# Filler products on TensorE, sums taken over by accumulating transfers, and context rows asked for earlier, in a sequence-alignment and channel-mix kernel

## The edit

TensorE gets products whose result nobody reads (`busy`: 512 columns, bf16): 24 at the start, 18 ahead of and 14 behind each `row_counts`, 22 behind each early unit, 8 and 14 around the first transposes of the channel-mix. VectorE's 96 additions of the early tiles go: ScalarE copies each tile from PSUM to a stage in SBUF (`take_early`), in turn with the six parts of the next unit's matrices, and GpSimd's queue starts two accumulating transfers a unit (4 tiles, 1 MB each) from the stages to `acc`. The next unit's context rows are asked for ahead of the unit's accumulating transfers. The column numbers `iota1` are made earlier, as the filler reads them.

```diff
+        filler = iota1[:, 0:C // 2].bitcast(BF16)
+        estage = [etmp[:, :, :], part(reg_b, 27584, 4 * C, "p (n c) -> p n c", n=4)]
+        early_added = [sem("early_added0"), sem("early_added1")]
 # GpSimd
-            for u in range(EARLY + 2):
-                load_parts(u)
+            load_parts(0)
+            load_parts(1)
+            for u in range(EARLY):
+                if u >= 1:
+                    load_parts(u + 1)
+                tile = JT * UNITS[u][1]
+                for h in range(2):
+                    if u < B:
+                        pool.wait_ge(x_again[tile // GT + h], 16)
+                    pool.wait_ge(early_taken, JT * u + 4 * h + 4)
+                    if u:
+                        pool.wait_ge(early_added[h], 16 * u)
+                    pool.dma_start(acc[:, tile + 4 * h:tile + 4 * h + 4], estage[h],
+                                   accum_op=ALU.add).then_inc(early_added[h], 16)
+            load_parts(EARLY + 1)
 # ScalarE
+            def take_early(u, m):
+                q = JT * u + m
+                if u and m % 4 == 0:
+                    act.wait_ge(early_added[m // 4], 16 * u)
+                act.wait_ge(early_in_psum, q + 1)
+                act.activation(estage[m // 4][:, m % 4], ps[EBANK[m % 4]][:, :], ACT.Copy).then_inc(early_taken, 1)
...
                     if u % B < B - 1 and u:
                         act.wait_ge(early_in_psum, JT * u)
-                    if u % B < B - 1:
-                        for step in range(3 * UC):
-                            path_part(u + 1, step // 3, step % 3)
+                    for m in range(JT):
+                        take_early(u, m)
+                        if u % B < B - 1 and m < 3 * UC:
+                            path_part(u + 1, m // 3, m % 3)
 # TensorE
+            def busy(n, bank):
+                for _ in range(n):
+                    pe.matmul(ps[bank][:, :], identw[:, :], filler, start=True, stop=True)
...
             pe.wait_ge(const_ready, 1)
+            busy(24, 7)
             turn_level(0)
...
                 if k in STAGE_BLOCK:
+                    busy(18, 5)
                     row_counts(STAGE_BLOCK.index(k))
+                    busy(14, 5)
                 if k in UNIT_AT:
                     early_expand(UNIT_AT[k])
+                    busy(22, 5)
...
             expand(1)
+            busy(8, 5)
             transposes(0)
+            busy(14, 5)
 # VectorE
-            def add_early(u, m):
-                tile = JT * UNITS[u][1] + m
-                if u < B:
-                    dve.wait_ge(x_again[tile // GT], 16)
-                else:
-                    dve.wait_ge(early_taken, JT * (u - B) + m + 1)
-                dve.wait_ge(early_in_psum, JT * u + m + 1)
-                dve.tensor_tensor(acc[:, tile], acc[:, tile], ps[EBANK[m % 4]][:, :], ALU.add).then_inc(early_taken, 1)
-
             for t in reversed(range(NT)):
                 k, i = t // TB, NT - 1 - t
-                if k + 2 in UNIT_AT and t % 4 == 0 and t % TB >= TB // 2:
-                    add_early(UNIT_AT[k + 2], (TB - 4 - t % TB) // 4)
...
-            for m in range(JT):
-                add_early(EARLY - 1, m)
...
                 if g == 0:
-                    dve.wait_ge(early_taken, JT * EARLY)
+                    for h in range(2):
+                        dve.wait_ge(early_added[h], 16 * EARLY)
```

More of the change, by code:

```diff
@@ L439, in _ @@
                                      base=0, pattern=[[-1, P]], channel_multiplier=1))
+            after(pool.iota(iota1[:, :], pattern=[[1, N]], base=1, channel_multiplier=0,
+                            allow_small_or_imprecise_dtypes=True))
             after(pool.memset(tiny[:, :], 1e-34))
@@ L470, in _ @@
                 after(pool.memset(nbsel[SEG * b:SEG * b + SEG, b:b + 1], -1.0))
-            after(pool.iota(iota1[:, :], pattern=[[1, N]], base=1, channel_multiplier=0,
-                            allow_small_or_imprecise_dtypes=True))
             after(pool.memset(padm[:, :], UP))
```

## The program it belongs to

```python
def align_one(small, large):                 # small = ctx[b], large = layernorm(x)[b]
    D = pairwise_euclidean(small, large)     # 1024 x 1024
    R = D[i, j] + min(R[i-1, j], R[i, j-1], R[i-1, j-1])
    i_idx, j_idx, valid = backtrack(R)       # from the last corner to the first
    return zeros(T_large, d).at[j_idx].add(small[i_idx] * valid)

x = x + align(ctx, layernorm(x))
h = layernorm(x);  h_prev = h shifted by one row
r = sigmoid((mu_r*h + (1-mu_r)*h_prev) @ W_r.T)
k = (mu_k*h + (1-mu_k)*h_prev) @ W_k.T
x = x + r * (square(relu(k)) @ W_v.T)
```

## Where the time went without the edit

| what | us |
|---|---|
| time, median of 3 (lowest to highest) | 1507.14 (1506.21 to 1507.62) |
| the profiled execution's own time, and its span | 1504.2, span 1502.1 |
| VectorE busy (share of the span) | 1325.6 (88%) |
| TensorE busy, mean granted clock | 1010.0 (67%), 0.784 |
| backward half, first step to last counts | about 706 to 1160 |
| row counts of the first three stages turned into matrices from | 841.59, 951.29, 1062.01 |

### One profiled run, no edit

The page is one execution under the profiler, slowest core; times in us unless marked ns, Lnnn a source line. Parts: engine busy times, 40 slices in busy tenths (PEclk is TensorE's granted clock), DMA queues, the critical chain, the costliest instruction groups (busy, mean ns, idle before and its releaser), DMA issues.

```text
span 1502.1 us, 20360 instructions
## 1 busy us (share of the span) xinstructions
PE 1010.0 (67%) x4152; PEld 675.2 (45%) x4152; DVE 1325.6 (88%) x9709; ACT 548.7 (37%) x830; POOL 160.3 (11%) x167
## 2 busy tenths in 40 slices
PE   4779899846633433330232677678677699999998
PEld 3663333313211112320111444445444588888887
DVE  6689999999999999999999899799796588787673
ACT  4445454334223332110111441440540255555553
POOL 4000000000000000000000000000000234343342
PEclk9889999977767666555555677676677799999999
DMA  8337554556468886472111112112112001010001
GB/s 295 48 43 137 135 134 92 114 80 127 87 155 228 224 244 134 64 218 98 32 32 33 49 49 81 58 61 72 54 45 62 5 29 57 29 56 27 17 29 43
DMA packets 195645, 134.44 MB, mean 89 GB/s; under 512 B 148768, under 2 KB 153888, under 8 KB 195520
## 3 DMA queue, kind: packets, MB, share of 16 engines
q1 hardware_dynamic: 171728, 73.61, 23.8%
q10 hardware_dynamic: 19200, 42.21, 8.4%
q0 software_dynamic: 4592, 17.32, 3.8%
HBM read 80.84 MB, written 52.28 MB: 89 GB/s over the span
## 4 chain that ended last, share of the span: by engine, by line
DVE 65%; PE 25%; ACT 4%; issue 3%; DMA 2%; SPq 0%; POOL 0%; ACTq 0%; POOLq 0%; DVEq 0%
DVE rrow L1091 18%; PE ps L969 16%; DVE reg_b L1139 10%; DVE rrow L1087 10%; DVE reg_b L1143 9%; DVE reg_b L1095 4%; DVE reg_b L1099 4%; DVE mrow L1084 4%; DVE reg_a L1122 3%; PE ps L929 2%; PE ps L951 2%; PE ps L917 1%; PE ps L802 1%; PE ps L828 1%; PE ps L961 1%
## 5 line engine op out<-in xcount | busy, mean ns | idle before, releaser
L1139 DVE TENSOR_TENSOR_SCAN reg_b<-reg_b 128x33 fp8e4<-128x33 bf16 x1120 | 324.5, 290 | 1.8
L1091 DVE TENSOR_TENSOR_SCAN rrow<-mrow,rrow,reg_b 128x33 f32<-128x33 f32 x1120 | 320.0, 286 | 0.0
L839 PE MATMUL ps<-reg_a,reg_b 128*128 128x512 f32 x448 | 212.2, 617 | 16.4 <-ACT reg_b L594 15.6
L1084 DVE TENSOR_TENSOR mrow<-rrow 128x32 f32<-128x32 f32 x1120 | 215.8, 193 | 0.6
L929 PE MATMUL ps<-reg_b,identb 128*128 128x128 f16 (+1 forms) x576 | 129.8, 399 | 123.1 <-ACT reg_b L701 77.7
L917 PE MATMUL ps<-slot 128*128 128x512 f32 x384 | 141.1, 539 | 70.7 <-DVE reg_a L1122 45.8
L1143 DVE STREAM_SHUFFLE reg_b<-reg_b 128x1 bf16<-128x1 bf16 x1120 | 169.4, 151 | 0.1
L1087 DVE STREAM_SHUFFLE rrow<-rrow 128x1 f32<-128x1 f32 x1120 | 169.1, 151 | 0.2 <-issue 0.2
L929 PEld LDWEIGHTS ps<-reg_b,identb 128*128 128x128 f16 x576 | 67.8, 121 | 182.0 <-issue 54.3
L917 PEld LDWEIGHTS ps<-slot 128*128 128x128 f32 x384 | 99.0, 272 | 112.3 <-DVE reg_a L1122 61.8
L839 PEld LDWEIGHTS ps<-reg_a,reg_b 128*128 128x128 f32 x448 | 82.8, 195 | 111.6 <-issue 95.9
(11 more groups left out here) (153 smaller groups left out, 2074.3 us busy)
## 6 DMA issues: line engine op xcount, KB each, us to landing
reg_b<-in_ctx SPq DMA_DIRECT2D x16, 1024.0 KB, 8.8
d_scratch<-reg_b ACTq DMA_DIRECT2D x64, 256.0 KB, 4.5
part_scratch<-halves ACTq DMA_DIRECT2D x32, 512.0 KB, 5.6
slot<-part_scratch POOLq DMA_DIRECT2D x16, 1024.0 KB, 5.8
reg_b<-d_scratch SPq DMA_DIRECT2D x56, 256.0 KB, 7.6
choice_scratch<-reg_b ACTq DMA_DIRECT2D x16, 528.0 KB, 5.4
reg_b<-choice_scratch SPq DMA_DIRECT2D x16, 528.0 KB, 3.5
reg_a<-in_x SPq DMA_DIRECT2D x8, 1024.0 KB, 14.8
```

What stands on the lines that cost most here:

```text
L839: pe.matmul(ps[q % 4][:, :], ctxT[n % 2][:, k, P * b:P * b + P], xnT[:, k, N * b + C * h:N * b + C * h + C], start=(k == 0), stop=False)
L1084: dve.tensor_tensor(mrow[:, r, 0:W], rrow[:, (r - 1) % RR, 1:W + 1], rrow[:, (r - 1) % RR, 0:W], ALU.min).then_inc(dve_step, 1)
L1091: dve.tensor_tensor_scan(rrow[:, r, 1:W + 2], mrow[:, r, :], dring[:, k % 2, t % TB, :], rrow[:, r, 0:1], ALU.min, ALU.add).then_inc(dve_s ...
L1139: dve.tensor_tensor_scan(ring_out[:, (t - 1) % RING, 1:W + 2], choice[:, t % RING, :], ring[:, t % RING, 1:W + 2], ring[:, t % RING, 0:1], ...
```

## Expected

With the additions off VectorE, the loop of ScalarE and TensorE was taken to bound the backward half. Stages giving 11 to 12 us and the channel-mix about 3 summed to about -15 us: 1492 us, 8 in 10 between 1462 and 1522.

## On the chip

The kernel now needs 1.0% less time.

The changed kernel took 1490.67 us, median of 4 runs (1488.05 to 1492.91), beside 1506.75 us for the kernel before: a ratio of 0.9898, 95% interval 0.9886 to 0.9911, so some 16 us faster. The profiled execution took 1489.5 us, its span 1487.8 us. The mean granted clock went from 0.784 to 0.806, and VectorE's busy time from 1325.6 to 1273.2 us.

A forecast was written before the change was run, and what follows sets the result against it.

The forecast's parts named there:

- The 82.6 us forecast to leave VectorE: Backward half: 96 additions, 57 us, plus 25.9 us of waits leave VectorE; about 1425 us if nothing else bound.
- A stage would take about 106 us for 109.7: Backward half: a stage is 39 + 3 x 22.5 us; three stages give 11 to 12 us back.
- 22.5 forecast: Backward block: copies and matrix parts about 12 us, mark conversion 1.9, counts 7.3; with waits about 22.5 us.
- the first block 38.0 to 39.0 (39): First block of a stage: matrices ready 16.8 us after the counts, so the block takes about 39 us.
- The filler would hide behind ScalarE's copies and hold the clock: Early units: 22 filler products hide if TensorE is at full clock, and hold the raised clock (mean 0.87) longer.
- The filler's share was put at 3 us, at the channel-mix: Start of the channel-mix: a warmer start gives about 3 us.
- Transfers that take 15 us: Accumulating 1 MB transfers, two a unit, pace ScalarE at 30 us; 12 units add about 60: 1565 us; slower overall 0.26.

## Review

### Why the prediction came out right

The prediction was 1492 us for a measured 1490.67, from 1506.75.

**The main cause.** The change took some 82.5 us off VectorE (96 additions of 0.59 us on the chain and 25.9 us in which they waited), and VectorE was then no longer what paced the backward half: a serial loop of ScalarE and TensorE was. From the end of one block's counts ScalarE made eight copies and six matrix parts, then converted the next block's marks, and only then could TensorE count again. That took 22.9 us in a block where ScalarE also makes the next unit's matrices (a block with parts), where VectorE's 64 steps need 20.8, and 38 to 39 us for the first block of a stage. So VectorE waited 53.7 us for counts, and 12.4 us more at the end. That it is ScalarE's order, and neither the filler nor the transfers, two runs show. Without the filler the block still took 22.9 us. With the filler out and the conversion of the marks pulled ahead of the third copy, nothing else changed, the block took 18.5 us and the kernel 1462.72 us, against 1495.26 us without that edit; VectorE's waits for the counts fell from 58.4 to 28.5 us.

**The 82.6 us forecast to leave VectorE would mostly not arrive.** Right. 66 us came back as waits of VectorE for TensorE's counts; what did not come back, some 16 us, is the gain (14.3 us between the two spans).

**A stage would take about 106 us for 109.7, and three would give 11 to 12 us back.** Right: the two whole stages took 105.7 and 105.2 us, and the three gave 12.0. The terms of the sum were less exact. A block with parts took 22.9 us (22.5 forecast), the first block 38.0 to 39.0 (39). The block without parts took 21.1 us and not 22.5, as ScalarE has only its copies there; the filler, 4.7 us, stood on its chain, and the marks were ready about 2 us before it ended.

**The filler would hide behind ScalarE's copies and hold the clock.** Half right. In a block with parts it hid: 22.9 us with it and without. The mean clock rose from 0.776 without it to 0.806 with it. But the counts come between the filler and the next unit's first products, and there it stood at 0.53, 0.50 and 0.70 in three blocks in a row, where the first of these showed 0.65 without the filler. Nor were these products what the block waited for. The Trainium skill (TensorE: Matmul & The Clock Gate, Why this matters for your kernels) advises against idle gaps between bursts of products, since the rate drops after them. The traces agree as to the clock: 0.50 through the counts behind a gap of 6.2 us, 0.67 where filler stood in the gap. They show no gain from that in this block, as the counts took 7.4 us at either clock.

**The filler's share was put at 3 us, at the channel-mix.** The place was mostly wrong and the sum too low. Without it the changed kernel took 0.993 of the time before, with it 0.9898: about 5 us. In the two profiled executions, 7.7 us apart in span, about 7 us are at the row counts: from the end of the counts to ScalarE's taking of the result, the three stages took 9.4, 12.0 and 11.4 us without filler, 8.1, 9.1 and 8.5 with it. A further 2.8 us lie between the last counts and the channel-mix's steady products, and 1.4 us arose ahead of the first stage, where the two kernels are alike; without the filler, shorter blocks without parts gave some 3.5 us back. The channel-mix's start itself came 1.8 us sooner against the last counts than in the kernel before (41.8 for 43.5 us). The sum came out because the terms' errors were small and of both signs, which is partly luck: the row counts, which the forecast left at their old length, took 0.4 to 2.0 us less a stage than before, and the channel-mix gave 1.8 us for the 3. The same filler put into the kernel before made that slower, 1510.33 us, ratio 1.004: there it delays the counts of a stage's first block by 4.7 us.

**Transfers that take 15 us would have made it slower.** Did not happen: the accumulating transfers of 1 MB landed in 7.1 and 8.0 us, and no copy waited for one. The forecast did not weigh the order of the requests. With the next unit's context rows asked for behind the accumulating transfers, TensorE waited 17.4 us for them and the kernel took 1507.04 us in a single run beside 1505.03 for the kernel before: by that run the gain would have been gone.

### What to carry to other kernels

When work leaves the engine that sets the pace, follow one round of the loop through the engines that take it over, in their program order, and compare its length with what is left on the first engine; the difference of the two rounds, not the work removed, sets the gain. In such a loop look for the one instruction that another engine is waiting for and pull it ahead of work that nobody waits for: here a conversion of 1.9 us, moved ahead of six copies, was worth twice what the whole change had given. Filler for the clock paid here only where the products that came next were on the chain (the row counts above all), and cost up to its full 4.7 us where such products stood in line behind it.

### What the runs showed of the hardware

TensorE's counts, 32 products over 128 strided fp16 columns, took 7.3 to 7.4 us whatever the clock: 7.43 us at 0.50, 7.27 us at a mean of 0.69 and, in the kernel before, of 0.87. In one block with parts (880 to 897 us of the kernel after) the granted clock fell while they ran, without any gap inside them: 1.00 in the filler just ahead, 0.67 in them, 0.50 behind them.

A small transfer landed later behind large ones. In the run without filler and with the marks converted ahead of the third copy, the counts' 64 KB transfer is issued while accumulating transfers and context rows are on the way. Its line in the list of DMA issues, 690 to 1160 us, first of the kernel after, then of that run:

```profile
count_scratch<-cnt SPq DMA_DIRECT2D x17, 64.0 KB, 1.9
```

```profile
count_scratch<-cnt SPq DMA_DIRECT2D x17, 64.0 KB, 7.5
```

The median to landing rose from 1.9 to 7.5 us, though SyncE's queue starts this transfer and GpSimd's the large ones. The Trainium skill (DMA: Bandwidth & Descriptors, Issuing engines are not separate DMA queues) says that transfers of all issuing engines end up on the same 16 DMA engines and interleave there; the two medians agree with that. A large one did so too: the 1 MB of context rows, now asked for some 0.5 us behind an accumulating transfer, landed in 10.0 us (median of 16), where it had taken 5.8 in the kernel before. At the second stage the counts' transfer took 2.96 us in the kernel after, where it was issued 11.1 us behind the last request for context rows, 4.16 us without the filler (9.1 us behind it), and 7.03 us with the marks converted sooner as well (6.3 us behind it); no run changed this distance alone. That the row counts took 12.0 us there without the filler, for 9.1 with it, is for the most part these 1.2 us and TensorE's row-count products, 3.6 us at a clock of 0.50 for 2.0 us at 1.00.
